# Writing out all 32 batch tiles of a pairwise-product kernel instead of looping over two of them

**Profile.** How to read it: one execution, slowest core, us unless ns; L and a number is a source line. 1 busy time by engine, 2 the same in 40 slices (tenths; PEclk the granted TensorE clock), 3 DMA queues, 4 the chain that set the end, 5 groups by cost and what they waited for, 6 DMA issues and landing times.

```text
span 1344.6 us, 16055 instructions
## 1 busy us (share of the span) xinstructions
PE 1277.1 (95%) x5504; PEld 659.0 (49%) x5504; DVE 1179.4 (88%) x1504; ACT 66.8 (5%) x65; POOL 0.7 (0%) x6
## 2 busy tenths in 40 slices
PE   7999999999999999999999999999999999999994
PEld 3555454454445454554554554544455445554452
DVE  5999898998989989899898998998988989989895
ACT  0000000000000000000000000000000000000000
POOL 0000000000000000000000000000000000000000
PEclk9999999999999999999999999999999999999997
DMA  9999999999999999999999999999999999999998
GB/s 397 419 428 431 426 432 429 416 433 425 421 420 419 418 431 424 427 403 411 427 420 416 415 416 431 418 419 424 421 409 429 414 422 415 404 432 425 412 396 348
DMA packets 39177, 562.18 MB, mean 418 GB/s; under 512 B 4480, under 2 KB 4864, under 8 KB 10496
## 3 DMA queue, kind: packets, MB, share of 16 engines
q1 hardware_dynamic: 34560, 528.50, 93.7%
q10 hardware_dynamic: 4608, 33.56, 5.9%
HBM read 41.94 MB, written 520.09 MB: 418 GB/s over the span
## 4 chain that ended last, share of the span: by engine, by line
PE 42%; DMA 39%; DVE 12%; issue 5%; DVEq 0%; SPq 0%; ACT 0%
DMA out<-stage 38%; PE slot L252 23%; PE slot L260 17%; DVE stage L298 12%; PE slot L217 3%; DMA x_rows<-x 1%; SPq L170 0%; DVEq L289 0%; ACT x_turned L195 0%; DVEq L136 0%; DVEq L107 0%
## 5 line engine op out<-in xcount | busy, mean ns | idle before, releaser
L298 DVE TENSOR_TENSOR stage<-slot,x_rows 128x512 f32<-128x512 f32 (+15 forms) x1504 | 1179.4, 852 | 149.9 <-PE slot L252 98.8
L252 PE MATMUL slot<-w,x_turned 64*128 64x512 f32 (+5 forms) x2624 | 1086.6, 540 | 40.5 <-DVE stage L298 39.0
L260 PE MATMUL slot<-w,x_turned 64*128 64x512 f32 (+3 forms) x2368 | 976.2, 542 | 0.8
L260 PEld LDWEIGHTS slot<-w,x_turned 64*128 64x128 f32 x2368 | 398.8, 190 | 418.7 <-DVE stage L298 261.4
L252 PEld LDWEIGHTS slot<-w,x_turned 64*128 64x128 f32 x2624 | 418.8, 188 | 217.1 <-DVE stage L298 180.7
L195 ACT ACTIVATE x_turned<-slot 128x1024 f32<-128x1024 f32 x64 | 65.5, 1023 | 1235.0 <-PE slot L217 1235.0
L217 PE MATMUL slot<-identity,x_rows 128*128 128x128 f32 x512 | 70.8, 282 | 8.4 <-DMA x_rows<-x 8.4
L217 PEld LDWEIGHTS slot<-identity,x_rows 128*128 128x128 f32 x512 | 55.5, 142 | 31.7 <-DVE stage L298 18.9
L195 ACT ACT_TABLE_LOAD x1 | 1.3, 1283 | 1.2 <-PEq L319 1.2
L184 POOL TENSOR_SCALAR_AFFINE_SELECT identity<-identity 128x128 f32<-128x128 f32 x1 | 0.3, 293 | 0.2 <-POOL identity L182 0.2
L182 POOL MEMSET identity<- 128x128 f32 x1 | 0.2, 205 | 0.3 <-POOLq L319 0.3
## 6 DMA issues: line engine op xcount, KB each, us to landing
out<-stage SPq DMA_DIRECT2D x32, 3776.0 KB, 18.5
out<-stage SPq DMA_DIRECT2D x32, 3264.0 KB, 18.6
out<-stage SPq DMA_DIRECT2D x32, 2752.0 KB, 16.8
out<-stage SPq DMA_DIRECT2D x32, 2240.0 KB, 19.0
out<-stage SPq DMA_DIRECT2D x32, 1728.0 KB, 18.0
out<-stage SPq DMA_DIRECT2D x32, 1216.0 KB, 17.1
x_rows<-x ACTq DMA_DIRECT2D x32, 1024.0 KB, 11.9
out<-stage SPq DMA_DIRECT2D x32, 896.0 KB, 17.8
```

Source lines behind the costliest of these rows:

```text
L252: done = nc.tensor.matmul(even_slot[:, col:col + cols], x_turned[0:EMBED, i // 2, :], w[0:EMBED, wcol:wcol + cols], start=True, stop=True)
L260: done = nc.tensor.matmul(odd_slot[:, col:col + cols], x_turned[EMBED:P, i // 2, :], w[EMBED:P, wcol:wcol + cols], start=True, stop=True)
L298: done = nc.vector.tensor_tensor(stage_of(k)[:, a:a + n], slot[:, col:col + n], x_rows[:, buffer, j * EMBED:j * EMBED + n], MULT)
```

**Starting point.**

- time before, median of 3: 1346.63 us (1346.45 to 1346.65)
- the profiled execution's own time: 1346.46 us
- its span, first to last instruction: 1344.6 us
- TensorE matmul busy: 1277.1 us (95%)
- VectorE busy: 1179.4 us (88%)
- ScalarE busy: 66.8 us (5%)
- bytes moved by DMA: 562.18 MB, mean 418 GB/s
- HBM read, written: 41.94 MB, 520.09 MB
- mean granted TensorE clock: 0.978 of full speed

**Computes.**

```python
v_i = feature_emb[:, idx_i, :]
v_j = feature_emb[:, idx_j, :]
proj = jnp.einsum('bpe,pfe->bpf', v_i, W)
return proj * v_j          # (4096, 496, 64) f32
```

**Modification.** The loop is gone: Python now calls the tile's function 32 times, so that each engine's program holds all 32 tiles, with constants as semaphore counts and addresses. The instructions that do the work, their order, their waits and all buffers are the same.

```diff
-        def over_tiles(engine, tile):
-            tile(0, 0, True, False)
-            with engine.Fori(0, (TILES - 2) // 2) as n:
-                tile(2 * n + 1, 1, False, False)
-                tile(2 * n + 2, 0, False, False)
-            tile(TILES - 1, 1, False, True)
+        def over_tiles(tile):
+            for t in range(TILES):
+                tile(t, t % 2, t == 0, t == TILES - 1)
...
-            over_tiles(sp, tile)
+            over_tiles(tile)
```

More of the change, by code:

```diff
@@ L209, in _ @@
             evacuate_turned(1, 0, FIRST_TURN_SLOT)
-            over_tiles(act, tile)
+            over_tiles(tile)
         @block.tensor
@@ L278, in _ @@
             turn(0, 0, FIRST_TURN_SLOT)
-            over_tiles(pe, tile)
+            over_tiles(tile)
         @block.vector
@@ L301, in tile @@
                         done.then_inc(unit_done, 1)
-            over_tiles(dve, tile)
+            over_tiles(tile)
 def kernel(r_feature_emb, L0_rec_W):
```

**Forecast.** The prediction took the stores, through 16 full DMA engines, to bound the kernel. It summed 0 us for the removed register work and about 20 us for code fetch: 1346.6 + 20 = 1366 us, range 1345 to 1377 us.

**After the run.** The edit hardly moved the run time (-0.37%).

The kernel with all tiles written out takes 1341.62 us (six runs, 1341.08 to 1341.93) against 1346.56 us for the one before beside it: a ratio of 0.9963, 95% interval 0.9953 to 0.9973.

The account below looks back on a forecast made before the run.

Parts of the forecast that it names:

- The stores bound the kernel: Whole run: DMA stores set the pace; 16 engines busy at 418 GB/s, VectorE waiting 45.2 us for stores.
- all 16 DMA engines are full: Middle of the run: DMA share 1.00, so the engines have no idle time to fill.
- What is removed feeds no DMA engine sooner, so it is worth nothing: Loop's register work and branches on TensorE, VectorE, ScalarE and SyncE: removing them counts 0 us.
- 0.84 MB more code is fetched: Instruction queues: 32 written tiles need about 0.96 MB of code, 0.84 MB more, through the full DMA engines.
- The fetch comes through one full DMA engine and costs about 20 us: Larger queue's 0.70 MB more through one engine at 26 GB/s: 27 us, about 20 after others leave it bandwidth.
- The strongest way to the other side: Register work delays stores; constants give back about 0.3 us a tile, fetch spread evenly: 1339 us; chance of faster 0.10.

**Why the prediction was wrong.**

**The cause.** The kernel executes 2,843 fewer instructions (13,212 instead of 16,055), register operations and branches, and such instructions cost time here even on an engine for which nothing waits. The pace is set by one of the 16 DMA engines, whose store packets are 2 to 3% longer than the usual ones (38.94 us of stores a tile, where the median lengths give 37.86 us), which works some 7 us behind the others, and whose packets get longer with the count of instructions. With the tiles written out the late engine's stores go from 38.94 to 38.73 us a tile, and the kernel from 1346.6 to 1341.6 us. The strongest evidence is the opposite change: 7,392 register and branch instructions added on GpSimd, which is idle and for which nothing waits, made the kernel 16.6 us slower, 2.2 ns for each, and the late engine's stores 39.25 us a tile. In that run, as with the tiles written out, the late engine had 2.4 us a tile beside its stores, about what its loads of x need (2.5 us), so it waited for no other engine. SyncE's loop put back alone cost 2.2 ns for each of its 663 instructions, VectorE's 2.1 ns for each of 691, TensorE's 2.5 ns for each of 1,306; TensorE's 3.3 us are clear of the noise; the 1.5 us of each of the other two are not, by their intervals. ScalarE's 183 were not tried alone.

**"The stores bound the kernel": right.** VectorE waits 45.0 us for stores after, 45.2 us before. But "all 16 DMA engines are full" was too simple a reading of a share of 1.00: one is always behind, and the others get new work only at its pace, as VectorE refills the stage only when the last packet has landed.

**"What is removed feeds no DMA engine sooner, so it is worth nothing": the step that failed first.** The prediction counted 0 us for the register work, as the DMA engines have no idle time to fill; it was worth 4.9 us. It is true that the register work of VectorE and SyncE did not lie on the path: VectorE's loop put back alone brought back 5% of "issue" in the chain of waits, 67 us, for 1.5 us of time, and 4 us of delay ahead of every store cost 1.4 us in all against the same work behind it. TensorE's 2.5 ns for an instruction leaves little for a place on the path beside the 2.2 ns of the idle GpSimd. What was missed is that instructions cost something beside the time of the engine that runs them: they lengthen the packets of the late DMA engine.

**"0.84 MB more code is fetched": near.** It was 0.71 MB, 37 packets more in the larger queue.

**"The fetch comes through one full DMA engine and costs about 20 us": the step that failed most.** The kernel got faster with the fetch in it, and taking TensorE's 0.60 MB of fetches away (its loop put back) made it 3.3 us slower. The fetch does not go through the engine that sets the pace: one of the larger queue's packets takes 0.93 us, 37 more of them are 1.1 us a tile, and the late engine's time beside its stores is 2.37 us a tile with them and 2.33 us before, when none was fetched in the middle of the run. Which of the other engines carries it the trace doesn't tell. If it is one, it has about as much room (0.9 us a tile, the 38.73 us of the late engine's stores less 37.81 us at the usual lengths), so that most would be hidden; this is an estimate. What the fetch costs is small and not settled: at 2.2 ns for an instruction, 2,843 fewer would give 6.3 us back where 4.9 us were measured, which leaves 1.4 us for it, while TensorE's loop with its 1,306 more would cost 2.9 us where 3.3 us were measured, which leaves nothing. The Trainium skill (Runtime: NRT & Kernel Launch, Instruction fetch mechanics) says that the sequencer streams a long program in blocks of 16 KiB and that the cost is mostly hidden; the 43 packets for 0.70 MB and the time agree.

**"The strongest way to the other side": near in time (1339 us), wrong in kind.** It had the stores issued sooner. They are, by 0.14 us each, but two runs with the same empty loop added on SyncE, behind each store (1371.4 us) or ahead of it (1372.8 us), show that this is worth next to nothing, as a store stands in the queue for longer than that: issued 4.0 us later it lands 15.2 us after its issue, else 19.2 us. That its time is near is luck.

**What stays open.** How an executed instruction comes to lengthen a DMA engine's packets. Each run timed here comes with the span and the granted clock of its core, so instructions were presumably being recorded in all of them, and the recording itself may be what slows that engine; then a run without it would gain less or nothing. No run here leaves the recording out. The Trainium skill (NOTIFIC — the notification-queue block, Constraints, capacities, measured rates, and The AWS profiler on NQ 0) says that a record costs the engine that retires the instruction no cycles and is written out over AXI, for the profiler to HBM; that would be such a path, and no trace here shows it. The Trainium skill (DMA: Bandwidth & Descriptors, Latency and other measured facts) says that DMA engines 7 and 15 are usually slower than the others in traces; this trace agrees that one of 16 is, by 2 to 3%, but doesn't name it. Also open is why the same turns on SyncE, behind each store, cost 29.8 us, 13 us more than on GpSimd: the late engine's stores take 39.20 us a tile there, less than with the turns on GpSimd, and the tile 42.10 us against 41.63 us, so the rest is time beside its stores. A part may be the last store of a tile, 2.1 us late there.

**What to carry to other kernels.**

When DMA sets the pace, look at the packets of one transfer by their end and not only at the mean share of 16 engines: if the last few end alone, one after another, one engine decides, and what touches that engine counts. In such a kernel register work on idle engines need not be free (about 2 ns an instruction here, presumably while recorded), while microseconds of delay ahead of a queued store, or 5% of "issue" in the chain of waits, may cost almost nothing. Test a path by adding to it: the same work in another place or on an idle engine separates "it is late" from "it is there".

**What had not been expected of the hardware.**

- In the kernel before, one DMA engine's packets of 30,208 bytes take 1144 ns on average in tiles 12 to 29, where the usual length is 1119 ns. In tile 0 no engine lies behind; from tile 12 to tile 30 the one is 6.7 to 8.1 us behind.
- 7,392 register and branch instructions on an idle GpSimd slow this kernel, which its stores bound, by 16.6 us, 1.2%.
- A pass of 16 turns of an empty loop on SyncE delays what follows by 4.0 us, some 0.25 us a turn, though its two instructions show only 33 and 45 ns as their own:

```profile
L169 SPq ALU_OP  x3584: 32/33/47, 24.1 to 1359.3; - x200
L169 SPq COMPARE_BRANCH  x3584: 40/45/50, 24.2 to 1359.4; - x200
```
